# A transformer kernel on eight cores whose list of steps is put in a new order

**Profile.** One profiled execution on the slowest core, in us unless ns is written; L12 is line 12 of the kernel. 1 busy time (PEld: TensorE's weight loads), 2 busy tenths in 40 slices (PEclk: granted clock), 3 DMA queues, 4 the chain that ended last, 5 costly groups with the idle time before them and its releaser, 6 DMA issues.

```text
span 439.8 us, 8237 instructions; the slowest of 8 cores (432.5 to 439.8 us)
## 1 busy us (share of the span) xinstructions
PE 413.6 (94%) x3329; PEld 222.2 (51%) x3329; DVE 329.0 (75%) x455; ACT 241.7 (55%) x293; POOL 49.9 (11%) x99
## 2 busy tenths in 40 slices
PE   3999999898999989999999998899999999999996
PEld 1445444334555534444444443335556477777773
DVE  3486289869778989989999778884278569888843
ACT  4545363346899941177764566468999254343210
POOL 9331000000000002313215300000000000000000
PEclk9889999989899999999999999989999999888999
DMA  7976979986558350536146233000364994989310
GB/s 217 298 250 168 230 178 231 222 255 188 195 153 279 147 192 26 113 80 178 31 82 207 64 95 108 1 1 3 99 192 130 311 355 143 288 290 309 133 38 24
DMA packets 44678, 71.49 MB, mean 163 GB/s; under 512 B 4297, under 2 KB 16586, under 8 KB 44514
## 3 DMA queue, kind: packets, MB, share of 16 engines
q1 hardware_dynamic: 44066, 69.92, 54.8%
q10 hardware_dynamic: 576, 1.05, 0.7%
HBM read 57.22 MB, written 1.05 MB: 132 GB/s over the span
## 4 chain that ended last, share of the span: by engine, by line
PE 77%; ACT 8%; DMA 5%; DVE 5%; issue 3%; SPq 1%; POOL 0%; DVEq 0%; ACTq 0%
PE banks L556 13%; PE banks L558 13%; PE banks L557 13%; PE banks L858 7%; PE banks L672 5%; PE banks L697 5%; PE banks L725 5%; ACT probs L1014 4%; PE banks L792 3%; PE banks L730 3%; DMA k_stack<-stage 3%; PE banks L810 2%; ACT raw L992 2%; DMA raw<-in_w1T 2%; DVE maxima L1140 1%
## 5 line engine op out<-in xcount | busy, mean ns | idle before, releaser
L1140 DVE TENSOR_REDUCE maxima<-banks 128x2 f32<-128x1024 f32 x64 | 74.5, 1216 | 5.8 <-PE banks L672 5.8
L1014 ACT ACTIVATE probs<-banks 128x1024 f32<-128x1024 f32 x64 | 61.8, 1026 | 4.0 <-PE banks L697 3.5
L966 ACT ACTIVATE stage<-banks,qkv_bias 128x512 f16<-128x512 f32 x32 | 22.0, 688 | 67.5 <-PE banks L558 64.1
L672 PE MATMUL banks<-k_stack,q_stack 97*128 97x512 f16 x128 | 34.1, 393 | 7.6 <-DVE maxima L1140 3.7
L1380 DVE SCALAR_TENSOR_TENSOR stage<-banks,qkv_bias,stage 128x512 f16<-128x512 f32 x32 | 23.8, 747 | 22.6 <-ACT stage L966 22.6
L697 PEld LDWEIGHTS banks<-q_stack,k_stack 99*128 99x128 f16 x384 | 25.5, 99 | 27.4 <-ACT probs L1014 18.7
L556 PE MATMUL banks<-ctx_hl,w_hi 128*128 128x512 f16 x96 | 37.7, 392 | 0.5 <-issue 0.5
L558 PE MATMUL banks<-ctx_hl,w_lo 128*128 128x512 f16 x96 | 37.8, 393 | 0.0
L557 PE MATMUL banks<-ctx_hl,w_hi 128*128 128x512 f16 x96 | 37.6, 391 | 0.0
L697 PE MATMUL banks<-q_stack,k_stack 99*128 99x128 f16 (+1 forms) x384 | 35.9, 240 | 1.7 <-ACT probs L1014 1.0
L725 PE MATMUL banks<-probs,v 128*32 128x128 f32 (+1 forms) x768 | 35.3, 318 | 0.0
(11 more groups left out here) (201 smaller groups left out, 902.4 us busy)
## 6 DMA issues: line engine op xcount, KB each, us to landing
raw<-in_gu SPq DMA_DIRECT2D x10, 1024.0 KB, 5.6
k_stack<-stage SPq DMA_DIRECT2D x72, 128.0 KB, 3.7
raw<-in_w1T SPq DMA_DIRECT2D x6, 1024.0 KB, 6.1
raw<-in_w2T SPq DMA_DIRECT2D x6, 1024.0 KB, 7.4
v<-in_gu SPq DMA_DIRECT2D x6, 1024.0 KB, 12.4
raw<-in_w SPq DMA_DIRECT2D x5, 1024.0 KB, 5.8
k_stack<-in_dw SPq DMA_DIRECT2D x5, 1024.0 KB, 7.4
q_stack<-stage SPq DMA_DIRECT2D x24, 128.0 KB, 4.2
```

Source lines behind the costliest of these rows:

```text
L672: mm = nc.tensor.matmul(pairs[MAX_PAIR[st]][:, i, :], q_stack[0:ROWS_MAX, h, P * t:P * t + P], k_stack[0:ROWS_MAX, h, S * c:S * c + S], st ...
L966: nc.scalar.activation(stage[:, j % STAGES, 0, :], bank[pair_bank(st)], ACT.Identity, bias=bias)\
L1014: nc.scalar.activation(probs[:, i_st % 2, 2 * j:2 * j + 2, :], pairs[j][:, :, :], ACT.Exp, scale=SCALE).then_inc(exp_done.sem, 1)
L1140: nc.vector.tensor_reduce(maxima[:, g, 2 * j:2 * j + 2, t:t + 1].rearrange("p h o -> p (h o)"), pairs[MAX_PAIR[st]][:, :, :], AX, ALU.max) ...
```

**Old kernel.**

| | before |
|---|---|
| three runs, slowest core | 432.07 us (median), 429.36 and 440.35 us |
| profiled execution, slowest core | span 439.8 us |
| cores of the profiled execution | 432.5 to 439.8 us |
| PE busy (TensorE matmul) | 413.6 us, 94% |
| DVE busy (VectorE) | 329.0 us, 75% |
| ACT busy (ScalarE) | 241.7 us, 55% |
| POOL busy (GpSimd) | 49.9 us, 11% |
| chain that ended last | PE 77%, ACT 8%, DMA 5%, DVE 5%, issue 3% |

**Task.**

```python
x = x + xattn0(layernorm(x), ctx, ctx)        # 16 heads, no mask
x = x + ffn0(layernorm(x))                    # 512 -> 2048 -> 512
x = x + xattn1(layernorm(x), ctx, ctx, mask)  # 16 heads, key mask
x = x + moe1(layernorm(x))                    # 8 experts, top 2, 512 -> 2 * 512 -> 512

def xattn(x_q, x_k, x_v):
    Q, K, V = heads(x_q @ W_Q + b_Q), heads(x_k @ W_K + b_K), heads(x_v @ W_V + b_V)
    attn = softmax(Q @ K.T / sqrt(32))
    return merge(attn @ V) @ W_O + b_O

def ffn0(x):
    def bitlinear(x, w, b):                   # weights to -1, 0, 1; rows of x to 8 bits
        return act_quant(rmsnorm(x)) @ weight_quant(w).T + b
    return bitlinear(gelu(bitlinear(x, w1, b1)), w2, b2)
```

**Change tried.** The list of steps is written in a new order from its second step to its last. The same steps stand in it, and no operation, engine or buffer is changed. Beside that, the N step of a group g below 3 was put into the list by a program, right behind the last W step of its group; it is now a token of the list (N.0.0), some steps further back. The lists of layer 1 are changed in the same way and are left out here.

```diff
--- before.py
+++ after.py
@@ -91,52 +91,50 @@
 
 
 LAYER0_MAXIMA = """
-    const opening ctx.1 V.0.0.0 load.c1 V.0.1.0 w.K0 V.0.2.0 V.0.3.0 s.norm0.0 s.norm0.1 load.K0 s.norm0.2 load.x0
-    n.norm0.0 n.norm0.1 load.c2 s.norm0.3 n.norm0.2 load.Q0 load.a2 V.0.3.1 V.0.2.1 ctx.2 n.norm0.3 V.0.0.1 K.0.1.1
-    load.a1 w.Q0 V.0.1.1 maskin X.0.0 K.0.0.2 X.0.1 load.a0 X.0.2 X.0.3 K.0.0.0 Q.0.0 Q.0.1 K.0.1.2 K.0.0.1
-    M.0.0.0.0 load.a4 M.0.0.3.1 M.0.0.0.1 abs.0 abs.1 K.0.1.0 M.0.1.3.1 M.0.0.3.0 K.0.2.2 abs.2 M.0.1.3.0 load.a3
-    M.0.0.1.1 Q.0.2 M.0.1.1.0 M.0.0.2.0 K.0.2.1 M.0.0.1.0 M.0.1.2.1 bias.0 K.0.3.0 M.0.0.2.1 abs.3 M.0.1.1.1 load.a5
-    M.0.1.2.0 Q.0.3 rows.0.0 M.0.1.0.1 M.0.2.3.1 K.0.3.2 M.0.2.1.0 K.0.2.0 M.0.2.2.1 load.a6 load.a7 M.0.1.0.0
-    V.0.3.2 M.0.2.2.0 abs.4 M.0.3.0.0 rows.0.1 M.0.2.1.1 K.0.3.1 M.0.2.0.0 M.0.3.3.1 abs.5 V.0.1.2 M.0.3.0.1
-    M.0.3.2.1 M.0.3.2.0 M.0.2.3.0 abs.6 V.0.0.2 M.0.3.1.1 M.0.3.3.0 M.0.2.0.1 load.O0 abs.7 M.0.3.1.0 w.O0 V.0.2.2
+    const opening w.K0 ctx.1 V.0.0.0 load.K0 s.norm0.0 V.0.1.0 s.norm0.1 n.norm0.0 load.c1 load.x0 s.norm0.2 V.0.2.0
+    load.c2 n.norm0.1 s.norm0.3 V.0.3.0 load.a2 load.Q0 n.norm0.2 n.norm0.3 V.0.2.1 ctx.2 V.0.0.1 X.0.0 K.0.0.1 w.Q0
+    X.0.1 load.a0 load.a1 V.0.3.1 K.0.0.2 X.0.2 X.0.3 K.0.0.0 Q.0.0 K.0.1.2 bias.0 K.0.1.1 Q.0.1 abs.0 M.0.0.0.0
+    K.0.1.0 M.0.0.1.1 M.0.0.3.0 load.a4 maskin K.0.2.2 M.0.0.2.0 M.0.1.2.1 M.0.1.2.0 load.a3 abs.1 K.0.2.1 M.0.1.3.1
+    M.0.1.3.0 Q.0.2 M.0.0.3.1 K.0.3.0 load.a5 M.0.0.2.1 abs.2 M.0.0.0.1 M.0.0.1.0 Q.0.3 M.0.1.1.1 abs.3 K.0.3.2
+    M.0.1.0.0 M.0.1.0.1 load.a6 rows.0.0 V.0.1.1 M.0.2.2.1 abs.4 M.0.1.1.0 M.0.2.1.0 K.0.2.0 abs.5 M.0.2.1.1
+    M.0.3.0.1 V.0.3.2 abs.6 load.a7 M.0.3.2.0 M.0.3.0.0 M.0.2.3.0 K.0.3.1 M.0.2.3.1 M.0.2.2.0 M.0.3.3.1 V.0.1.2
+    M.0.2.0.1 M.0.3.2.1 load.O0 load.t0 M.0.3.3.0 abs.7 V.0.0.2 M.0.3.1.0 M.0.2.0.0 M.0.3.1.1 rows.0.1 w.O0 V.0.2.2
 """
 
 LAYER0_ATTENTION = """
-    S.0.0.0 means tern.0 load.t0 S.0.0.1 load.t1 load.t2 W.0.0.0 S.0.0.2 maskrow W.0.0.1 tern.1 S.0.0.3 load.t3
-    rows.0.2 W.0.0.2 S.0.1.0 tern.2 W.0.0.3 load.t4 S.0.1.1 W.0.1.0 S.0.1.2 load.x1 W.0.1.1 tern.3 S.0.1.3 load.t5
-    W.0.1.2 rows.0.3 S.0.2.0 tern.4 W.0.1.3 S.0.2.1 load.t6 bo.0 W.0.2.0 S.0.2.2 W.0.2.1 S.0.2.3 tern.5 W.0.2.2
-    S.0.3.0 W.0.2.3 S.0.3.1 W.0.3.0 tern.6 S.0.3.2 W.0.3.1 S.0.3.3 tern.7 N.0.3.0 N.0.3.1 N.0.3.2 w.K1 W.0.3.2
-    W.0.3.3 P.0.0 load.t7 P.0.1 O.0.0 s.norm2.0 N.0.3.3 load.K1 n.norm2.0 O.0.1 late.0 C.0.0 s.norm2.1 O.0.2 K.1.2.0
-    s.norm2.2 n.norm2.1 K.1.2.2 K.1.0.2 O.0.3 C.0.1 R.0.0 n.norm2.2 K.1.1.2 s.norm2.3 U.0.0 n.norm2.3 K.1.3.0 C.0.2
-    R.0.1 K.1.3.1 C.0.3 A.0.0
+    S.0.0.0 S.0.0.1 means tern.0 W.0.0.0 load.t1 S.0.0.2 W.0.0.1 maskrow tern.1 load.t2 S.0.0.3 load.t3 W.0.0.2
+    S.0.1.0 rows.0.2 W.0.0.3 tern.2 S.0.1.1 load.t4 W.0.1.0 load.t5 N.0.0 S.0.1.2 W.0.1.1 tern.3 S.0.1.3 W.0.1.2
+    S.0.2.0 rows.0.3 W.0.1.3 tern.4 N.0.1 S.0.2.1 W.0.2.0 S.0.2.2 tern.5 N.0.2 W.0.2.1 S.0.2.3 W.0.2.2 S.0.3.0
+    W.0.2.3 tern.6 S.0.3.1 load.t6 W.0.3.0 S.0.3.2 W.0.3.1 tern.7 S.0.3.3 W.0.3.2 bo.0 N.0.3.0 N.0.3.1 W.0.3.3
+    N.0.3.2 load.t7 w.K1 load.x1 P.0.0 load.K1 P.0.1 late.0 O.0.0 O.0.1 s.norm2.0 N.0.3.3 O.0.2 n.norm2.0 K.1.2.2
+    s.norm2.1 K.1.1.2 K.1.0.2 C.0.0 n.norm2.1 K.1.3.0 s.norm2.2 K.1.1.0 O.0.3 s.norm2.3 C.0.1 n.norm2.2 bias.1 b2
+    K.1.0.1 C.0.2 n.norm2.3 R.0.0 K.1.3.1 R.0.1 U.0.0 C.0.3 R.0.2
 """
 
 LAYER0_NET = """
-    U.0.1 K.1.1.0 load.V1 Z.0.0 R.0.2 K.1.2.1 R.0.3 A.0.1 U.0.2 b2 Z.0.1 K.1.0.1 G.0.0 bias.1 U.0.3 A.0.2 Z.0.2
-    G.0.1 A.0.3 K.1.1.1 K.1.3.2 Z.0.3 G.0.2 s.norm1.0 w.V1 s.norm1.1 s.norm1.2 G.0.3 n.norm1.0 s.norm1.3 n.norm1.1
-    n.norm1.2 n.norm1.3 load.Q1 load.O1 w.Q1 K.1.0.0 V.1.3.1 X.1.0 X.1.1 mask X.1.2 X.1.3 V.1.2.0 late.1 Q.1.0 w.O1
-    Q.1.3
+    U.0.1 A.0.0 load.Q1 K.1.2.0 Z.0.0 U.0.2 A.0.1 R.0.3 Z.0.1 K.1.2.1 G.0.0 load.V1 U.0.3 A.0.2 Z.0.2 G.0.1 A.0.3
+    s.norm1.0 Z.0.3 n.norm1.0 w.V1 K.1.1.1 K.1.3.2 G.0.2 mask w.Q1 load.O1 G.0.3 s.norm1.1 s.norm1.2 s.norm1.3
+    V.1.3.1 n.norm1.1 n.norm1.2 n.norm1.3 K.1.0.0 X.1.0 X.1.1 X.1.2 X.1.3 w.O1 bo.1 V.1.2.0 Q.1.0 late.1 Q.1.2 Q.1.1
...
@@ -145,8 +143,6 @@
     for token in listing.split():
         step = tuple(int(part) if part.isdigit() else part for part in token.split("."))
         steps.append(step)
-        if step[0] == "W" and step[2:] in [(g, SC - 1) for g in range(NG - 1)]:
-            steps.append(("N", *step[1:3], None))
     return steps
 
 
@@ -1163,7 +1159,7 @@
                     dve.wait_ge(mrows_landed, 64 * n)
                 nc.vector.transpose(m_rows[:, :], m_parts[:, :]).then_inc(mrows_made.sem, 1)
 
-            def divide_by_sums(l, g, t):
+            def divide_by_sums(l, g, t=None):
 
                 values, sums = (bank[b] for b in pv_banks(g))
                 piece = (l, g, t)
```

More of the change, by code:

```diff
@@ L119 @@
 """
 LAYER1_MAXIMA = """
[L122 to L126, removed]
@@ L127 @@
-    M.1.3.3.1 M.1.3.3.0 E.1.3.3.1 E.1.3.3.0 M.1.1.1.0 rows.1.1 V.1.1.0 S.1.0.0 V.1.3.0 S.1.0.1 W.1.0.0 rows.1.2
-    load.u1 S.1.0.2 W.1.0.1 load.g0 S.1.0.3 W.1.0.2 S.1.1.0 W.1.0.3 L.1.3 S.1.1.1 split.g1 W.1.1.0 S.1.1.2 W.1.1.1
-    load.u0 S.1.1.3 rows.1.3 split.u1 W.1.1.2 S.1.2.0 W.1.1.3
+    M.1.0.3.1 E.1.0.3.1 M.1.0.0.0 Q.1.3 E.1.0.0.0 M.1.0.1.0 V.1.1.1 M.1.0.3.0 E.1.0.1.0 E.1.0.3.0 M.1.1.3.0
+    E.1.0.2.0 V.1.2.1 M.1.0.2.0 M.1.0.2.1 M.1.1.3.1 V.1.0.0 E.1.0.2.1 E.1.0.1.1 E.1.0.0.1 M.1.2.0.0 M.1.1.2.1
@@ L130 @@
+    M.1.0.1.1 M.1.2.1.1 M.1.2.1.0 V.1.3.2 E.1.3.2.1 L.1.0 M.1.1.1.1 E.1.3.0.1 M.1.0.0.1 M.1.2.0.1 E.1.3.1.1 V.1.1.2
+    M.1.1.2.0 M.1.3.2.1 M.1.2.2.1 M.1.3.0.1 V.1.0.1 M.1.3.1.1 E.1.3.0.0 load.g1 M.1.2.2.0 M.1.1.0.0 M.1.1.0.1
+    M.1.3.0.0 M.1.2.3.0 M.1.3.1.0 V.1.2.2 E.1.3.1.0 E.1.3.2.0 rows.1.0 M.1.3.2.0 load.u1 M.1.2.3.1 V.1.0.2 E.1.3.3.1
+    M.1.3.3.1 M.1.3.3.0 M.1.1.1.0 rows.1.1 E.1.3.3.0 V.1.1.0 S.1.0.0 V.1.3.0 S.1.0.1 W.1.0.0 N.1.0 rows.1.2 S.1.0.2
+    W.1.0.1 L.1.3 S.1.0.3 W.1.0.2
 """
@@ L132 @@
 LAYER1_ATTENTION = """
-    S.1.2.1 split.g0 W.1.2.0 S.1.2.2 W.1.2.1 S.1.2.3 W.1.2.2 split.u0 load.g2 S.1.3.0 W.1.2.3 S.1.3.1 N.1.3.0
-    W.1.3.0 S.1.3.2 W.1.3.1 S.1.3.3 W.1.3.2 N.1.3.1
+    S.1.1.0 W.1.0.3 S.1.1.1 load.g0 split.g1 W.1.1.0 S.1.1.2 W.1.1.1 load.u0 rows.1.3 S.1.1.3 W.1.1.2 split.u1 N.1.1
+    S.1.2.0 W.1.1.3 S.1.2.1 split.g0 W.1.2.0 S.1.2.2 W.1.2.1 S.1.2.3 load.u2 split.u0 W.1.2.2 S.1.3.0 W.1.2.3 N.1.2
+    N.1.3.0 S.1.3.1 W.1.3.0 N.1.3.1 S.1.3.2 W.1.3.1 S.1.3.3 load.g2 W.1.3.2 N.1.3.2
@@ L135 @@
 """
 EXPERTS = """
-    P.1.0 N.1.3.2 W.1.3.3 P.1.1 O.1.0 s.normE.0 O.1.1 n.normE.0 N.1.3.3 O.1.2 load.u2 load.d0 exlo inputs O.1.3
-    gateup experts
+    P.1.0 W.1.3.3 P.1.1 O.1.0 s.normE.0 n.normE.0 O.1.1 O.1.2 inputs N.1.3.3 exlo O.1.3 load.d0 gateup experts
 """
```

**Forecast.** The prediction took TensorE to bound the kernel, so only its waits could be won. From 432 us it took off 5 for the new order and added 2 for the wait for c1, giving 429 us, range 422 to 436.

**After the run.** The kernel now needs 1.8% more time.

The new order is slower. The kernel after took 438.93 us (median of 4 runs, 438.39 to 440.28), the kernel before 431.12 us (median of 4); the ratio is 1.0181, with a 95% interval of 1.0142 to 1.022. The forecast was 429 us.

The account below looks back on a forecast made before the run.

Parts of the forecast that it names:

- the gain of 5 us: Over the whole list: a search over orders wins perhaps half of some 11 us of TensorE waits, 5 us.
- TensorE bounds the kernel, and only its waits can be won: Whole kernel: TensorE instructions fill 413.6 of the profiled 439.8 us, and the new list removes none.
- The wait in the opening and those inside the G steps stay: Opening step and G steps: waits of 7.1 us on w_hi and 3.3 us on ScalarE's copy stay.
- The exponentials no longer stand behind the first ternary pass, 2 us: End of layer 0's maxima: abs.7 earlier, two S steps before the first ternary pass; 2 of the 5 us won.
- Loading the key weight K0 ahead of the context part c1 makes a new wait of 2 us: After the opening: c1 at 18 us, its halves at 22.2, so TensorE newly waits about 2 us.
- On the other side: First 60 us: X.0.0 follows two V products; waits for norms and K, Q transfers, some 5 us more; 437 us.
- slower by over 2%: Whole kernel: the outcome of a slowdown above 2%, given a chance of 0.08.

**Why the prediction was wrong.**

The forecast was 429 us, a little faster, with 422 to 436 us as the range. It was 438.93 us, 1.8% slower than before (ratio 1.0181, 1.0142 to 1.022). The step that failed is the gain of 5 us: it was put down for the new order as a whole, and TensorE's idle time grew by 5.5 us instead (mean of the eight cores, 25.6 to 31.1 us), with some 2 us more for a clock at half speed.

**The main cause.** The new order takes products away from ahead of steps that have to wait for VectorE. Between the opening and the first transposes (X.0.0) of the normalised rows stand two products where five stood. The new order also loads the context part c1, which these two need, behind the key weight K0, a megabyte later. TensorE then has nothing to run for 3.4 us on the slowest core (2.7 to 4.3 us on the eight), and its clock falls to half for 3.4 or 6.8 us, which costs 1.5 to 2.8 us more. In the kernel before, three products moved behind X.0.0 and nothing else took it from 431.75 to 436.73 us (ratio 1.0152, 1.0092 to 1.0213), and the order of the two loads alone took it from 431.93 to 436.81 us (1.0107, 1.0053 to 1.0161). The two overlap in the new order, as both waits fall into the same microseconds: the first score step comes some 5.5 us later with the one, 4 us later with the other, and 4 us later in the new order, which has both. With the whole old order up to the end of layer 0's maxima put back into the new kernel it took 435.29 us (1.0056, 1.0014 to 1.0099), so this part carries half to two thirds of the loss. By the stages of the traces it is some 4 of 7 us.

**The rest of the loss** lies in the attention and the feed-forward net of layer 0. From the first score step of layer 0 to that of layer 1 the new kernel takes 196.2 us, the old order 193.3 to 194.0. In the attention TensorE waits 3.8 us for ScalarE's exponentials, where it waited 1.4 (mean of the eight cores), and the stretch takes 51.6 us instead of 49.7. In the net two K products stood between the first and second up projection (U.0.0 and U.0.1), and now none does; TensorE waits 2.4 us for VectorE to read its banks, which before it didn't, and on four of the eight cores, the slowest among them, the clock is at half for 3.4 us behind that. With everything ahead of the output projection put back the kernel still took 435.87 us (1.008, 1.0045 to 1.0115), and the whole stretch 196.5 us: with the old attention ahead of it, the new net makes the loss by itself.

Point by point:

- *TensorE bounds the kernel, and only its waits can be won.* Right. Its idle time went from 26.2 to 34.7 us on the slowest core of each profiled execution.
- *The wait in the opening and those inside the G steps stay.* Right: 7.9 and 3.3 us after, 7.1 and 3.3 us before.
- *Of the other 11 us of waits the new order wins half, 5 us.* This step failed. No row stood behind it: it was the assumption that a new order is a better one. The row maxima gave back some 1 us, and the wait of the output projection for the last division 1.2 us; the new waits, 3.4 us for the context, 2.4 us in the net and 2.4 us more for exponentials, took away more than that. The 11 us were also a little small: the waits listed beside the two that stay come to 11.8 us.
- *The exponentials no longer stand behind the first ternary pass, 2 us.* The mechanism was right: the exponentials of two score steps now run first, and the pass no longer waits for its load (1.3 us on the slowest core before). The 2 us were not won: TensorE's waits for exponentials grew by 2.4 us in the same attention, which took 51.6 us instead of 49.7.
- *Loading the key weight K0 ahead of the context part c1 makes a new wait of 2 us.* The mechanism was right, the size was too small. c1 was there at 19.0 us on the mean of the cores (20.0 on the slowest) instead of the 18 that was estimated, and the wait was 3.4 us on the slowest core. The half clock behind it, 1.5 to 2.8 us more, wasn't in the sum at all.
- *On the other side: the transposes follow only two products and wait for the norms, the maxima steps (M) wait for the transfers, 5 us more and nothing won behind it, 437 us.* This came nearest: too few products ahead of the transposes, and nothing won. It was named and left out of the sum; only "slower by over 2%" had a chance of its own, 0.08. The wait at the transposes doesn't show in the trace of the new kernel, since the wait for c1 ahead of it covers it. It shows as soon as that one is taken away: with c1 loaded first again TensorE waited 3.9 us at the transposes, and the kernel took 442.88 us.

**Why no single edit gave the time back.** The products ahead of the transposes are a fixed supply. With the old order up to the transposes and the new one behind them the kernel took 441.69 us, as the first M steps now waited 3.0 us for the queries' transfer: one of the three products that had covered it was gone. The order of the transfers was not tried by itself. With one K product put ahead of U.0.1 the wait of 2.4 us there became one of 2.6 us at the next step that needs VectorE, and the kernel took 440.94 us. The division moved back to its old place cost 443.72 us, as it then held up the ternary steps. In these edits no step's place could be judged without the steps around it.

What stays open: the 2 to 3 us behind the first score step are placed by the stages and the waits, but no edit that gives them back was found. The new attention with the old net behind it was not run, so the share of each is not shown. Nor was it tried whether the new order would gain with three more products ahead of X.0.0 and others moved up behind them.

**What to carry to other kernels.**

When a list of steps is put in a new order, count for each step that waits on another engine how many products TensorE has between the event that starts that engine's chain and the step, and set their time against the chain's; a product moved away from there isn't regained where it goes. Put a wait of TensorE of some 3 us down as more than its length: in the four kernels here with K0 loaded first the clock fell to half at this wait on 30 of 32 cores. And don't judge an order by one edit: the waits of a list are shared out among its steps, and an edit mostly moves one to the next step that can wait.

**What the runs showed of the hardware.**

- At a wait of 2.7 to 4.3 us that ended at 22 to 25 us, TensorE's granted clock fell to 0.50, its level of 1.2 GHz, on all eight cores, for 3.4 us or for twice that; matmuls of 512 columns that started 0.21 us apart then started 0.42 us apart. Cores with one list thus differ by over 1 us in this place alone (1.5 to 2.8 us lost). It doesn't follow every such wait: with one product moved in the net, one core waited 3.4 us here and kept 1.00, and the wait of 2.4 us in the new net was followed by 0.50 on four of eight cores.
- A VectorE reciprocal of 128x512 from PSUM took 3.36 us where a product of two such operands, one of them in PSUM, took 0.69 us. With the steps behind them the division held VectorE for 5.3 us, and its place among the ternary steps was worth some 3.5 us.
